# Dense products one unit ahead in the opening turn of the two max phases, another order at the end of the second phase, and the split of m in four pieces

## The chip, the cores and the metric

One core of a Trainium2 chip runs the whole kernel as one launch. The metric is the device time of that launch in microseconds. Times of the profile are microseconds from the first instruction unless marked ns.

## The reference

12500 nodes with 96 features and 200000 edges sorted by destination go through two graph networks, each with a residual and a layer norm. The first network sums edge messages per destination, the second takes twice a maximum over the rows of the sources:

```
h = relu(edge_attr @ W1.T + b1);  w = h @ W2.T + b2
agg = segment_sum(w * x[src], dst)
x = layernorm(x + relu(x @ Ws.T + bs + agg @ Wn.T + bn))
for n in (1, 2):                        # on h = x the first time
    m = relu(h @ Wp_n + bp_n)
    agg = segment_max(m[src], dst)      # 0 where a node has no edge
    h = h @ Ws_n + agg @ Wn_n + b_n
    if n == 1: h = relu(h)
    h = h / max(norm(h), 1e-12)
x = layernorm(x + h)
```

## The kernel before, in words

There are three phases: `ph` 0 is the edge network with the segment sum, `ph` 1 and 2 are the two max phases. The edges lie in 112 batches of 1792 (128 partitions by 14). A max phase has 14 turns `J` of 8 batches each. Four of the eight batches are **gathered**: GpSimd issues 14 indirect DMAs for each into one of four slots of `ring` (`gpsimd_program`, L1455), VectorE runs a maximum along the rows of each partition (`steps`, L2337), and TensorE picks the last row of each run with one-hot products (`extract`: a transpose at L1649, then 28 matmuls at L1653, which wait for `rows_ready`, the signal of `sum_up` of the batch before, L2363). The other four batches are **dense**: their rows are found by multiplying the whole table `m`, kept in SBUF as three bf16 parts in `m3_sb`, with 0/1 masks `a_sb` (`dense`, L1637, six matmuls of 512 columns for each of 49 cells); VectorE folds each cell into `acc` with a maximum (`cells`, L2324). A cell goes into one of four PSUM banks, so `dense` can be at most four cells ahead of `cells`: it waits for `cell_done`. What is doubled within the four dense batches comes by 12 more gathers per turn into `x_ring` (L1465) and is worked off in the next turn (`x_turn`, `x_turn_back`, `x_extract`, `x_carry`).

A turn is five units `u`: 0 to 3 for the gathered batches, and U = 4. Each engine has its own straight program `body_max(J, u)`, in which the order is written by hand: the 49 cells are cut into four parts per unit (3, 3, 2, 2 in units 0 to 3; 2, 2, 2, 3 in unit 4), and other work stands between the parts. In unit `u` an engine handles the extraction of batch `u - 1`. The dense part of unit 0 of turn 0 is done in the tail of the phase before (`begun_before`).

Masks: SyncE loads rows of `low_tab` (`load_low`, L1298, three buffers); ScalarE makes the near mask of a chunk of four cells (`near_mask`, L1913 and L1915) and for chunks 0, 3, 6, 9 also the far one (`far_mask_too`, L1921 and L1923); VectorE makes the other far masks (`far_mask`, L2164). They are made three chunks ahead.

Nodes: the sums of a turn's seven blocks of nodes are finished in the turn after. TensorE turns and multiplies them in units 3 and 4 (`sums_turned` L1488, `sums_used` L1495, `nodes_turned` L1503, `nodes_used` L1510). In phase 1 `nodes_used` has two banks only: it makes four blocks, waits for `half_copied` (ScalarE's copies, L1847 and L1853), then makes three. A phase starts its gathers when the last turn's `m` is stored (`m_stored`, L1218). `m` is also split into three bf16 parts on VectorE for the table of the next phase: `splits`, four linked instructions over 128 x 672 elements, two turns late, in unit 1 of phase 1, between `end_hots` and the last cell part.

The tail of a phase works off the last turn: `x_turn` to `x_carry`, the rows stored one after another (L1197), the sums loaded (`load_sums`, L1200), the nodes finished and stored, with the first dense unit of the next phase between them.

Of the kernel before, what the change touches and what calls it, by code (L numbers as in the profile page):

```python
# [7 lines left out]
ALU = mybir.AluOpType  # L8
# [905 lines left out]
def build_by_batch(nc, ctx, bounds_f, bounds_i, bounds_ready, fits, regular, regular_ready, src, dst, nxt, prv, far, near,  # L914
# [219 lines left out]
    def begun_before(J, u):  # L1134

        return is_int(J, 0) and u == 0
# [21 lines left out]
    def sync_program(sp):  # L1158
# [28 lines left out]
        for ph in range(3):  # L1187
# [138 lines left out]

            def body_max(J, u):
# [40 lines left out]
            def tail():  # L1368
                if ph == 0:
                    store_rows(BNB - 1, rows_out[:, 1, :])  # L1370
                else:
                    load_nodes(BNC - 1)
                    if ph == 1:
                        sp.wait_ge(m3_stored, 16 * (node_base + BNC - 2) + 16)
                        next_parts(3)
# [5 lines left out]
                if ph == 0:  # L1381
# [89 lines left out]
    def tensor_program(pe):  # L1471
# [9 lines left out]
        for ph in range(3):  # L1481
# [24 lines left out]
            def nodes_used(j):  # L1506
                pe.wait_ge(nodeT_copied, j + (node_base + 1))
                for c in range(b_size(j)):
# [3 lines left out]
                    if ph == 1 and c == 3:  # L1512
# [101 lines left out]
            def dense(J, u, part, of=ph):  # L1614
# [3 lines left out]
                for cell in cells_of(u, part):  # L1618
# [21 lines left out]
                    mm.then_inc(cell_ready, 1)  # L1640

# [71 lines left out]
            def body_max(J, u):  # L1713
                later, n = not is_int(J, 0), J * U + turn * U + u
                b = J * K + u
                parts = not begun_before(J, u)
                if parts:
                    dense(J, u, 0)
# [4 lines left out]
                if parts:  # L1723
                    dense(J, u, 1)
# [6 lines left out]
                if parts:  # L1731
                    dense(J, u, 2)
# [7 lines left out]
                if parts:  # L1740
                    dense(J, u, 3)
# [4 lines left out]
                if u == U and later and ph == 1:  # L1746
                    nodes_used(J - 1)
# [49 lines left out]
    def scalar_program(act):  # L1797
# [3 lines left out]
        for ph in range(3):  # L1801
# [135 lines left out]

            def copy_held(n):
# [18 lines left out]
            def body_max(J, u):  # L1957
                later, n = not is_int(J, 0), J * U + turn * U + u
                if not begun_before(J, u):
                    near_masks(J, u, 0)  # L1960
# [8 lines left out]
                if not begun_before(J, u):  # L1969
                    near_masks(J, u, 1)  # L1970
# [4 lines left out]
                if u < U:  # L1975
                    if not begun_before(J, u):
                        near_masks(J, u, 2)
# [711 lines left out]
```

## Time and profile before

| what | value |
|---|---|
| median of 3 runs | 4821.93 us (4805.47, 4821.93, 4891.45) |
| profiled execution, own time | 4853.69 us |
| its span | 4851.9 us |
| mean granted clock of TensorE | 0.805 |
| TensorE / VectorE / GpSimd busy | 92% / 72% / 72% |
| gathers of phase 1 begin / of phase 2 begin | 2061.21 / 3485.29 us |

The profiled execution stands 31.8 us over the median of the runs and 37.8 us under the slowest. Phase 0 lies ahead of 2061.21, phase 1 up to 3485.29, phase 2 behind that.

### The profile page before, as it was taken

How to read it: one execution, taken by the hardware profiler on the slowest of the kernel's cores; microseconds unless marked ns; L12 is line 12 of the kernel's file. 1: busy time of each engine (PE TensorE's matmuls, PEld its weight loads, DVE VectorE, ACT ScalarE, POOL GpSimd, SP SyncE). 2: the span in 40 equal slices, each digit the busy share in tenths (PEclk: the TensorE clock that was granted, in tenths of full speed). 3: DMA queues.
4: the chain of work that ended last, by engine and by line, in shares of the span. 5: the costliest groups of instructions: out<-in, count | busy, mean ns of one | idle time of the engine just before them, and what ended most of it. 6: DMA issues, size and time to landing. Idle time of an engine off the chain costs nothing.

```text
span 4851.9 us, 77695 instructions
## 1 busy us (share of the span) xinstructions
PE 4473.7 (92%) x24213; PEld 3449.0 (71%) x24213; DVE 3489.1 (72%) x8304; ACT 2344.7 (48%) x2431; POOL 3521.4 (73%) x3477
## 2 busy tenths in 40 slices
PE   7999989999988999989999999999799999999996
PEld 6888878888877888756666666666566666666664
DVE  5565555665566566578888888888578888888886
ACT  1122111212111121267767767776477777777673
POOL 7777777777777777377777777775277777777773
PEclk9965555555555555589999999999899999999997
DMA  4655565655565665755556555555455555555563
GB/s 89 67 84 71 77 68 79 79 73 80 74 72 81 81 80 80 128 126 129 129 123 134 131 128 132 129 132 130 138 119 124 127 131 131 126 127 136 120 132 70
DMA packets 606111, 517.67 MB, mean 107 GB/s; under 512 B 329265, under 2 KB 514930, under 8 KB 605282
## 3 DMA queue, kind: packets, MB, share of 16 engines
q1 hardware_dynamic: 494850, 343.34, 33.3%
q0 software_dynamic: 110944, 170.63, 23.6%
q8 instruction: 134, 2.20, 0.2%
q14 instruction: 183, 1.50, 0.1%
HBM read 452.72 MB, written 60.92 MB: 106 GB/s over the span
## 4 chain that ended last, share of the span: by engine, by line
PE 52%; POOL 23%; issue 13%; DVE 5%; ACT 3%; DMA 1%; another core or an unknown queue 1%; SPq 0%; DVEq 0%; POOLq 0%; ACTq 0%
POOL b_ring L1455 20%; PE b_ps L1637 12%; PE b_ps L1535 12%; PE b_ps L1546 11%; PE b_ps L1653 4%; PE b_ps L1526 4%; POOL b_x_ring L1465 3%; PE b_ps L1560 2%; PE b_ps L1510 2%; PE b_ps L1495 1%; PE b_ps L1550 1%; PE b_ps L1698 1%; PE b_ps L1497 1%; DVE b_ring L2337 1%
## 5 line engine op out<-in xcount | busy, mean ns | idle before, releaser
L1455 POOL DMA_INDIRECT b_ring<-b_m_tab,b_src_idx x1568 | 1681.6, 1072 | 663.1 <-issue 543.8
L1637 PE MATMUL b_ps<-b_a_sb,b_m_sb 128*96 128x512 bf16 x8232 | 1890.8, 384 | 89.5 <-DVE b_acc L2324 71.7
L1435 POOL DMA_INDIRECT b_ring<-x_rows,b_src_idx x1563 | 1498.3, 959 | 493.5 <-issue 471.1
L1637 PEld LDWEIGHTS b_ps<-b_a_sb,b_m_sb 128*96 128x96 bf16 x8232 | 1007.3, 125 | 798.5 <-DVE b_acc L2324 88.9
L2324 DVE TENSOR_TENSOR b_acc<-b_ps,b_acc 96x512 f32<-96x512 f32 x1316 | 899.7, 684 | 302.1 <-PE b_ps L1637 249.1
L1535 PEld LDWEIGHTS b_ps<-b_w2a_sb,b_hT 97*128 97x128 f32 x3126 | 682.8, 318 | 254.9 <-issue 185.2
L1535 PE MATMUL b_ps<-b_w2a_sb,b_hT 97*128 97x96 f32 x3126 | 752.8, 415 | 74.7 <-DVE b_ring L2184 40.1
L1546 PE MATMUL b_ps<-b_ring,b_hot 128*128 128x96 f32 x3126 | 729.1, 408 | 6.7 <-issue 6.6
L1915 ACT ACTIVATE b_a_sb<-b_a_sb,b_one_col 128x2048 bf16<-128x2048 bf16 (+1 forms) x364 | 692.9, 1904 | 11.8
L1913 ACT ACTIVATE b_a_sb<-b_low_in,b_minus_low 128x2048 bf16<-128x2048 bf16 (+1 forms) x364 | 689.7, 1895 | 15.5 <-PE b_ps L1637 12.8
L1546 PEld LDWEIGHTS b_ps<-b_ring,b_hot 128*128 128x128 f32 x3126 | 689.2, 320 | 7.8 <-issue 7.5
L2184 DVE TENSOR_TENSOR b_ring<-b_ps,b_ring 128x384 f32<-128x384 f32 (+1 forms) x447 | 224.5, 503 | 442.7 <-PE b_ps L1535 318.2
L2337 DVE SCALAR_TENSOR_TENSOR b_ring<-b_ring,b_keep 128x96 f32<-128x96 f32 x1456 | 463.9, 319 | 104.3 <-DMA b_ring<-b_m_tab,b_src_idx 63.1
L1862 ACT ACTIVATE b_hT<-b_ps,b_b_sb 96x512 f32<-96x512 f32 (+1 forms) x447 | 245.1, 624 | 564.1 <-PE b_ps L1526 538.4
L1465 POOL DMA_INDIRECT b_x_ring<-b_m_tab,b_x_idx x336 | 340.2, 1013 | 113.7 <-issue 101.8
L1653 PE MATMUL b_ps<-b_ring,b_hot 128*128 128x96 f32 x3136 | 408.2, 293 | 0.2 <-DVE b_rows_out L2363 0.2
L1653 PEld LDWEIGHTS b_ps<-b_ring,b_hot 128*128 128x128 f32 x3136 | 397.8, 209 | 10.7 <-issue 0.6
L1870 ACT ACTIVATE b_rows_out<-b_ps 128x96 f32<-128x96 f32 x112 | 28.1, 250 | 729.0 <-PE b_ps L1550 509.3
L2074 DVE TENSOR_TENSOR b_hot<-b_iota,b_end_rel 128x896 f32<-128x896 f32 x224 | 243.5, 1087 | 0.0
L1526 PE MATMUL b_ps<-b_ea_sb,b_w1r_sb 17*96 17x512 f32 (+1 forms) x894 | 217.8, 962 | 19.4 <-DVE b_scratch L2232 7.6
L2074 DVE TENSOR_TENSOR b_hot<-b_ps,b_rel 128x1792 f32<-128x1792 f32 x112 | 225.6, 2014 | 0.0
L1940 ACT ACTIVATE b_held_in<-b_ps 128x96 f32<-128x96 f32 x112 | 28.0, 250 | 407.0 <-PE b_ps L1659 407.0
(182 smaller groups left out, 4173.9 us busy)
## 6 DMA issues: line engine op xcount, KB each, us to landing
b_low_in<-b_low_tab SPq DMA_DIRECT2D x336, 512.0 KB
b_ea_sb<-b_ea SPq DMA_DIRECT2D x112, 256.0 KB
b_ring<-b_m_tab,b_src_idx POOLq DMA_INDIRECT x1568
b_ring<-x_rows,b_src_idx POOLq DMA_INDIRECT x1563
b_agg<-b_agg_tab SPq DMA_DIRECT2D x42, 336.0 KB
b_m_tab<-b_m_out SPq DMA_DIRECT2D x28, 504.0 KB
b_agg_tab<-b_rows_out SPq DMA_DIRECT2D x224, 48.0 KB
b_m_tab<-b_m_sb SPq DMA_DIRECT2D x28, 336.0 KB
```

The lines of the kernel that those rows point to most:

```text
L1435: pool.indirect_dma_start(ring[:, s, t, :], None, x_rows, bass.IndirectOffsetOnAxis(src_idx[:, s, t:t + 1], 0)).then_inc(gathered0[s][t // ...
L1455: pool.indirect_dma_start(ring[:, u, t, :], None, m_tab[ph - 1], bass.IndirectOffsetOnAxis(src_idx[:, u, t:t + 1], 0)).then_inc(gathered1[ ...
L1465: pool.indirect_dma_start(x_ring[:, t, :], None, m_tab[ph - 1], bass.IndirectOffsetOnAxis(x_idx[:, t:t + 1], 0)).then_inc(x_gathered, 16)
L1535: mm = nc.tensor.matmul(ps_w[g % 2][:, i * D:(i + 1) * D], hT[:, g, i * P:(i + 1) * P], w2a_sb[:, :], start=True, stop=True)
L1546: mm = nc.tensor.matmul(ps_sum[:, 0:D], hot[:, q, t, :], ring[:, s, t, :], start=t == 0, stop=is_int(b, 0) and t == b_steps(b) - 1)
L1637: mm = nc.tensor.matmul(ps_cell[cell_bank(cell)][0:D, :].rearrange("p (s n) -> p s n", s=ND), m3_sb[:, j, part3, :], a_sb[:, g % ABUF, h, ...
L1653: mm = nc.tensor.matmul(ps_agg[:, 0:D], hot[:, 0, t, :], ring[:, u, t, :], start=t == 0, stop=t == BG - 1)
L1913: nc.scalar.activation(to, low_in[:, g % LBUF, :, 0:n], ACT.Abs, bias=minus_low[:, 0:1]).then_inc(distance_ready, 1)
L1915: nc.scalar.activation(to, to, ACT.Relu, bias=one_col[:, 0:1], scale=-1.0).then_inc(near_made, 1)
L2074: return v.tensor_tensor(to, iota[:, 0:P].unsqueeze(1).to_broadcast([P, g, P]), at.unsqueeze(2).to_broadcast([P, g, P]), ALU.is_equal)
L2324: v.tensor_tensor(acc_end[:, :] if cell == CELLS - 1 else acc[:, :], of, acc[:, :], ALU.max).then_inc(cell_done, 1)
L2337: v.scalar_tensor_tensor(ring[:, u, t, :], ring[:, u, t - 1, :], keep[:, J * K + u, t:t + 1], ring[:, u, t, :], ALU.mult, ALU.max).then_in ...
```

## The change

1. **Opening turn** (both max phases): in turn 0 each unit does the dense part of the unit after it (`dense_unit`), on TensorE, ScalarE and VectorE; unit 4 of turn 0 has none. The order of cells and masks among themselves stays.
2. **Split of m** (phase 1): the four instructions stand at four places: behind `end_hots` and behind the last `steps` of unit 1, and the same in unit 2. The store of the parts goes from unit 2 to unit 3 on SyncE.
3. **`nodes_used` in unit 4** (phase 1): the first four blocks come behind two of the three cells of the last dense part, the other three behind the third cell; the wait for `half_copied` stands between.
4. **End of phase 1**: three mask jobs of the last unit (`far_mask_too(182)`, `near_mask(183)`, `near_mask(184)`) go to ScalarE's tail, three `load_low` and one load of a part of `m3_sb` go behind `load_sums` on SyncE, and `load_places(0)`, `load_runs(0)` with the waits ahead of them go from the last unit to behind `store_nodes(BNC - 1)`.

```diff
-    def begun_before(J, u):
-        return is_int(J, 0) and u == 0
+    def dense_unit(J, u):
+        return u + 1 if is_int(J, 0) else u
...
 # SyncE, body_max
-                for p in unit_chunks(u):
-                    g = (J + turn) * CHUNKS + p + ABUF + LBUF
-                    if g < 2 * BT * CHUNKS:
-                        load_low(g)
+                if not (last and ph == 1 and u == U):
+                    load_ahead(J, u)
...
-                if u == 2 and ph == 1 and not (is_int(J, 0) or is_int(J, 1)):
+                if u == U - 1 and ph == 1 and not (is_int(J, 0) or is_int(J, 1)):
                     store_parts(J - 2)
                 if u == U:
-                    if more:
+                    if more and not (last and ph == 1):
                         sp.wait_ge(x_gathered, J * (16 * ND * XT) + 16 * ND * XT * (turn + 1))
                         load_places(ahead)
...
 # SyncE, tail
                     load_nodes(BNC - 1)
-                    if ph == 1:
-                        sp.wait_ge(m3_stored, 16 * (node_base + BNC - 2) + 16)
-                        next_parts(3)
                     for i in range(ND):
                         store_rows(BNB - ND + i, rows_x[:, i, :])
...
+                if ph == 1:
+                    sp.wait_ge(m3_stored, 16 * (node_base + BNC - 2) + 16)
+                    next_parts(3)
+                    load_ahead(BT - 1, U)
                 if ph < 2:
                     store_parts(BNC - 2)
                 store_nodes(BNC - 1)
+                if ph == 1:
+                    load_places(0)
+                    load_runs(0)
...
 # TensorE
+            def dense_now(J, u, part):
+                if dense_unit(J, u) <= U:
+                    dense(J, dense_unit(J, u), part)
...
-                if parts:
-                    dense(J, u, 3)
+                if u == U and later and ph == 1:
+                    dense(J, u, 3, ph, 0, 2)
+                    nodes_used(J - 1, 0, 4)
+                    dense(J, u, 3, ph, 2, None)
+                    nodes_used(J - 1, 4, None)
+                else:
+                    dense_now(J, u, 3)
...
-                if u == U and later and ph == 1:
-                    nodes_used(J - 1)
...
 # ScalarE, body_max, unit 4
                     nodes_turned(J - 1)
-                    near_masks(J, u, 2)
+                    if not is_int(J, BT - 1):
+                        masks_now(J, u, 2)
                     nodes_used(J - 1)
...
-                if not begun_before(J, u):
-                    near_masks(J, u, 3)
+                if not (ph == 1 and is_int(J, BT - 1) and u == U):
+                    masks_now(J, u, 3)
...
 # ScalarE, tail
                     x_ends(BT - 1)
+                if ph == 1:
+                    far_mask_too(BT * CHUNKS)
+                    near_mask(BT * CHUNKS + 1)
                 sums_turned(BNC - 1)
+                if ph == 1:
+                    near_mask(BT * CHUNKS + 2)
...
 # VectorE, body_max, units 0 to 3
                     end_hots(J, u, b, 1)
                     if u == 1 and ph == 1 and J > 1:
-                        splits(J - 2)
+                        split_high(J - 2)
+                    if u == 2 and ph == 1 and J > 1:
+                        split_middle(J - 2)
...
-                if not begun_before(J, u):
-                    cells(J, u, 3)
+                cells_now(J, u, 3)
                 if u < U:
                     steps(J, u, n, 3)
+                    if u == 1 and ph == 1 and J > 1:
+                        split_rest(J - 2)
+                    if u == 2 and ph == 1 and J > 1:
+                        split_low(J - 2)
```

`masks_now` and `cells_now` are to `near_masks` and `cells` what `dense_now` is to `dense`. `split_high`, `split_rest`, `split_middle`, `split_low` are the four instructions of `splits`, each with the wait for the one before it ahead of it.

## Rows read from the trace of the kernel before

**Rows 1.** The page: shares of the chain that ended last; the costliest group.

```profile
PE 52%; POOL 23%; issue 13%; DVE 5%; ACT 3%; DMA 1%; another core or an unknown queue 1%; SPq 0%; DVEq 0%; POOLq 0%; ACTq 0%
...
L1455 POOL DMA_INDIRECT b_ring<-b_m_tab,b_src_idx x1568 | 1681.6, 1072 | 663.1 <-issue 543.8
```

**Rows 2.** Waits, 2260 to 3400 (phase 1): total us, times, longest.

```profile
PE b_ps L1637 <- DVE b_acc L2324: 34.2, 12, 3.1
...
PE b_ps L1510 <- ACT b_self_out L1853: 16.5, 11, 1.5
...
POOL b_x_ring L1465 <- PE b_ps L1698: 11.9, 2, 6.6
```

**Rows 3.** Waits, 3484 to 4850 (phase 2), GpSimd.

```profile
POOL b_ring L1455 <- issue: 238.6, 783, 0.3
```

**Rows 4.** TensorE's timeline in one turn of phase 1, its gaps in brackets.

```profile
2680.82 5.34 PE L1637 MATMUL b_ps<-b_a_sb,b_m_sb 128*96 128x512 bf16 x24
2689.01 1.82 PE L1637 MATMUL b_ps<-b_a_sb,b_m_sb 128*96 128x512 bf16 x6 [2.85 <-DVE b_acc L2324]
...
2691.31 5.99 PE L1653 MATMUL b_ps<-b_ring,b_hot 128*128 128x96 f32 x28
...
2710.47 3.26 PE L1653 MATMUL b_ps<-b_ring,b_hot 128*128 128x96 f32 x28
```

**Rows 5.** VectorE's timeline of the same turn, around the split.

```profile
2684.85 0.84 DVE L2278 CAST b_m_out<-b_m_sb 128x672 bf16<-128x672 f32 x1
...
2688.28 1.47 DVE L2324 TENSOR_TENSOR b_acc<-b_ps,b_acc 96x512 f32<-96x512 f32 x2
...
2690.91 0.25 DVE L2363 TENSOR_TENSOR b_rows_out<-b_ps,b_head_add 128x96 f32<-128x96 f32 x1
```

**Rows 6.** ScalarE's timeline of the same turn, unit 4.

```profile
2738.95 2.00 ACT L1921 ACTIVATE b_a_sb<-b_low_in,b_minus_far 128x2048 bf16<-128x2048 bf16 x1
...
2742.89 0.71 ACT L1847 ACTIVATE b_m_sb<-b_ps,b_zero_col 128x192 f32<-128x192 f32 x2
```

**Rows 7.** TensorE's timeline in turn 2 of phase 1.

```profile
2297.91 3.34 PE L1653 MATMUL b_ps<-b_ring,b_hot 128*128 128x96 f32 x28
```

**Rows 8.** TensorE's timeline in phase 2, two extractions behind short gaps.

```profile
4499.42 0.32 PE L1649 MATMUL b_ps<-b_ident,b_ring 128*96 128x128 f32 x1 [1.58 <-DVE b_ring L2337]
4499.67 3.34 PE L1653 MATMUL b_ps<-b_ring,b_hot 128*128 128x96 f32 x28
...
4592.97 0.32 PE L1649 MATMUL b_ps<-b_ident,b_ring 128*96 128x128 f32 x1 [1.50 <-DVE b_ring L2337]
4593.23 4.93 PE L1653 MATMUL b_ps<-b_ring,b_hot 128*128 128x96 f32 x28
```

**Rows 9.** TensorE's timeline, opening of phase 1.

```profile
2235.31 0.31 PE L1649 MATMUL b_ps<-b_ident,b_ring 128*96 128x128 f32 x1 [1.86 <-DVE b_ring L2337]
```

**Rows 10.** The chain that ended last, 2040 to 2260.

```profile
2229.14 5.41 DMA b_ring<-b_m_tab,b_src_idx
```

**Rows 11.** GpSimd's timeline, last gather of phase 1.

```profile
3365.98 0.94 POOL L1465 DMA_INDIRECT b_x_ring<-b_m_tab,b_x_idx  x1 [0.30 <-issue]
```

**Rows 12.** Timeline of all engines, end of phase 1.

```profile
3429.12 12.07 SPq L1298 DMA_DIRECT2D b_low_in<-b_low_tab  x3
...
3433.09 2.77 PE L1677 MATMUL b_ps<-b_ident,b_x_ring 128*96 128x128 f32 x12 [1.19 <-ACT b_self_out L1853]
...
3442.05 0.90 PE L1693 MATMUL b_ps<-b_ident,b_acc_end 96*128 96x96 f32 x4 [3.75 <-ACT b_x_ring L1949]
...
3463.74 1.73 PE L1488 MATMUL b_ps<-b_ident,b_agg 128*96 128x128 f32 x7 [5.45 <-DMA b_agg<-b_agg_tab]
```

**Rows 13.** The chain that ended last, 3390 to 3600.

```profile
3450.02 4.91 DMA b_agg_tab<-b_rows_x
...
3456.85 1.51 DMA b_agg_tab<-b_rows_x
```

**Rows 14.** GpSimd's timeline beside the split, phase 1.

```profile
2689.49 1.74 POOL L1455 DMA_INDIRECT b_ring<-b_m_tab,b_src_idx  x1 [0.30 <-issue]
```

More of the change, by code:

```diff
@@ L1325, in load_runs, with load_ahead @@
                                  ).then_inc(xrel_loaded, 16)
+            def load_ahead(J, u):
+                for p in unit_chunks(u):
+                    g = (J + turn) * CHUNKS + p + ABUF + LBUF
+                    if g < 2 * BT * CHUNKS:
+                        load_low(g)
             def body_max(J, u):
@@ L1504, in nodes_turned, with nodes_used @@
                 mm.then_inc(nodeT_ready, 1)
-            def nodes_used(j):
+            def nodes_used(j, first=0, last=None):
                 pe.wait_ge(nodeT_copied, j + (node_base + 1))
-                for c in range(b_size(j)):
+                if first:
+                    pe.wait_ge(half_copied, j + 1)
+                for c in range(b_size(j))[first:last]:
                     at = c if ph == 0 else c % 4
@@ L1511, in nodes_used @@
                                           nodeT[:, c * P:(c + 1) * P], wpsa_sb[:, ph, :], start=True, stop=True)
-                    if ph == 1 and c == 3:
+                    if ph == 1 and c == 3 and last is None:
                         mm.then_inc(ms_ready, 1)
@@ L1612, in body_sums, with dense @@
                     low_parts(d)
-            def dense(J, u, part, of=ph):
+            def dense(J, u, part, of=ph, first=0, last=None):
                 turn = (of - 1) * BT
                 unit = J * CELLS + turn * CELLS
-                for cell in cells_of(u, part):
+                for cell in cells_of(u, part)[first:last]:
                     if cell == CELLS - 1:
@@ L1715, in body_max @@
                 b = J * K + u
-                parts = not begun_before(J, u)
-                if parts:
-                    dense(J, u, 0)
+                dense_now(J, u, 0)
                 if u:
@@ L1722, in body_max @@
                     x_turn(J - 1)
-                if parts:
-                    dense(J, u, 1)
+                dense_now(J, u, 1)
                 if u:
@@ L1730, in body_max @@
                     sums_turned(J - 1)
-                if parts:
-                    dense(J, u, 2)
+                dense_now(J, u, 2)
                 if u:
@@ L1936, in near_masks, with masks_now @@
                         near_mask(g)
+            def masks_now(J, u, part):
+                if dense_unit(J, u) <= U:
+                    near_masks(J, dense_unit(J, u), part)
             def copy_held(n):
@@ L1968, in body_max @@
                     sums_turned(J - 1)
-                if not begun_before(J, u):
-                    near_masks(J, u, 1)
+                masks_now(J, u, 1)
                 if u:
@@ L2327, in cells, with cells_now @@
                         far_mask(g)
+            def cells_now(J, u, part):
+                if dense_unit(J, u) <= U:
+                    cells(J, dense_unit(J, u), part)
             def steps(J, u, n, g):
@@ L2425, in body_max @@
                     x_carries(J - 1, ND)
-                if not begun_before(J, u):
-                    cells(J, u, 0)
+                cells_now(J, u, 0)
                 if u:
@@ L2435, in body_max @@
                     node_first(J - 1)
-                if not begun_before(J, u):
-                    cells(J, u, 1)
+                cells_now(J, u, 1)
                 if u == 0:
@@ L2446, in body_max @@
                     x_keeps(J)
-                if not begun_before(J, u):
-                    cells(J, u, 2)
+                cells_now(J, u, 2)
                 if u == 0 and later:
```

40 lines of the change are left out of this document (23 added, 17 removed).

## The prediction

> **What bounds the kernel now.** I read the page first, then the waits, the timelines and the chain of waits. The chain gives TensorE 52% of the span and GpSimd 23% [rows 1]: the bound changes by phase. Phase 0 is not touched. In phase 2 GpSimd waits for nothing: its 783 gaps come to 238.6 us, at most 0.3 each [rows 3], so the gathers run as a gapless queue from 3485.29 to the end, and the end moves only if that start moves. In phase 1 the same queue was held up by TensorE twice only, for 11.9 us in all [rows 2], and its last gather was issued at 3365.98 [rows 11]; TensorE is what ends late, for it starts to turn the last turn's rows at 3433.09 [rows 12]. TensorE's own gaps in phase 1 are two per turn: 34.2 us in 12 waits for VectorE's `acc`, 16.5 us in 11 waits for ScalarE's copies of half the nodes [rows 2].
>
> **The split of m, the main term.** Before, in turns 2 to 13: the four pieces begin at 2684.85, and only behind them does `cells` go on, at 2688.28 [rows 5], which makes 3.43 or 0.86 a piece. TensorE has put four cells ahead into its banks at 2680.82 + 5.34 = 2686.16 and waits 2.85 until 2689.01 [rows 4]. The extraction behind it begins at 2691.31 and takes 5.99 instead of the 3.26 of the next one (2710.47) [rows 4] or the 3.34 of [rows 7]: the granted clock has fallen from 2.4 to 1.2 GHz. The time from 2686.16 to the next extraction's start is 24.3. Without gap and fall it would be one cell (5.34 / 4 = 1.33), the transpose (0.26) and what lies between the two starts less the slow part, 19.16 - (5.99 - 3.34) = 16.5: 18.1. So the split costs 6.2 a turn where the clock falls (9 of the 12 turns by the extraction's length), about 4.9 in two turns with an extraction near 4.2, and 3.3 in the one of [rows 7], where it stayed at 3.34. All of it: 9 x 6.2 + 2 x 4.9 + 3.3 = 69 us. That is the upper bound.
>
> After, I lay the same instructions in the new order from 2684.85 on. The first piece takes 0.86; the two cells and the far mask behind it 2.1; TensorE's fifth cell may go after the first of them, at 2686.4: gap 0.2. The last `steps` end near 2688.4, where the transpose can go: gap 0.5. Then comes the second piece ahead of `sum_up`, 0.25 [rows 5], and the 28 matmuls wait for `sum_up`: 2689.4, gap 0.65. Queued behind each piece on VectorE are thus `cells` (TensorE waits for it) or `sum_up` (the extraction waits for it). The extraction starts 1.9 earlier than the old 2691.31. In unit 2 the third and fourth piece do the same to a unit that had no gap before: with the clock kept, TensorE is ready for the extraction at 2706.2 and `sum_up` ends at 2706.9, against the old 2710.47. So 3.5 is won per slow turn, 2 in the two middling ones, 0.8 in the fast one: 9 x 3.5 + 2 x 2 + 0.8 = 36 us. The clock is the unsettled part. Gaps of 1.3 to 1.6 ahead of an extraction stand seven times in phase 2; [rows 8] are one that cost nothing (1.58, then 3.34) and one of the two that did (1.50, then 4.93). The new gaps sum to 1.4 in pieces, so I take 2 in 7: then 2.65 is lost, of which 1.1 comes back since VectorE catches up, 12 x 2/7 x 1.55 = 5. **Net 31 us.** Bounds: 36 - 12 x 1.55 = 17 with a fall every turn, 69 with no gap left. I take 31 because the pieces still stand in front of the two things TensorE waits for. On SyncE the store of the parts moves one unit on; its next reader is a phase away: nothing.
>
> By the Trainium skill, page TensorE: Matmul & The Clock Gate, section on what the clock gate does, the clock falls after an idle stretch of a free-running monitor, not with every gap. [Rows 8] agree in that like gaps end either way; read strictly, gaps in pieces would never cost it, and the term would be 36 instead of 31.
>
> **`nodes_used` in two halves.** 1.5 us of TensorE per turn look free to take [rows 2], but the wait ends with ScalarE, and ScalarE is busy with the far mask from 2738.95 and only starts the first half's copies at 2742.89 [rows 6]. TensorE fills the gap with a cell it would otherwise have done ahead of it; the second half starts when it did. **0 us** in turns 2 to 12; bounds 0 and 11 x 3 = 33 us, were the gap and the slow clock behind it both gone. If ScalarE were late elsewhere, `x_turn` would wait.
>
> **Opening turn, phase 1.** TensorE's ten cells of unit 1 fill the wait for the first gathers, and unit 4 is short of nine. But the gathers pace this stretch: at 2235.31, unit 3 of turn 1, TensorE again waits 1.86 for them [rows 9], and the chain there is a gather in flight, 5.41 [rows 10]. Whatever is won before that is given back there, since by then the same work is done in both orders. **0 us**; bounds -3 and +5 (the low loads share the DMA engines with that gather; unhidden, one load in its way would be of the size 5.41 less the 1.51 of a small transfer [rows 13]). ScalarE's masks keep up, being made three chunks ahead. If that cover failed, ten cells at 1.3 would be late, 13 us, once per phase. **Opening turn, phase 2**: the gather queue does not wait for any of it: 0, or the 13 us if the queue had to wait for a ring slot, which it never did [rows 3].
>
> **End of phase 1.** ScalarE no longer makes three mask jobs there (two instructions of 2 us each): the copies of `x_ring` don't wait (3.75 at 3442.05), the copies of the nodes come at once (1.50 and 1.19 of TensorE's waits go) [rows 2, 12]: 6.4 us up to the rows of the last batches. SyncE is no longer stuck in three `load_low` (12.07 from 3429.12) nor in seven loads of places and runs, so the first row store, which took 4.91 where the others take 1.51 [rows 13], should cost 1.51: 3.4 more. The stores are four in a row, then the sums; they landed for 3463.74 [rows 12], behind a gap of 5.45. TensorE's first dense cells of phase 2 cover some of the earlier landing but not more. With the last landing a little faster, **11 us**; bounds 4 (the sums share the DMA engines with a part of the table and two low loads, now issued right behind them) and 14.5 (also the clock kept high). The masks moved into ScalarE's tail run beside the wait for the rows and beside VectorE's first node steps; uncovered, each would cost 4. The loads now behind `store_nodes` are not wanted until 56 gathers have gone, 56 x (0.94 + 0.30) = 69 us. From 3474 instead of 3485 on, phase 2 runs as before.
>
> **Sum.** 31 + 0 + 0 + 11 = 42 us of 4853.69, that is 4811.7 for the profiled execution; it stands 31.8 over the median, which gives **4780 us**, 0.9% faster.
>
> **Rivals.** (a) *The gather queue becomes the bound of phase 1*: all 69 us go, and the nodes' wait too, up to the queue. Its last gather would end at 3366.9 - 11.9 = 3355.0, and its rows land 5.4 later: phase 1 can lose 3433.1 - 3360.4 = 73 us, with the end 84: 4738. For it: VectorE has gaps in unit 3 it could use. Against: each piece stands ahead of something TensorE needs. (b) *The stall only moves*: gaps and falls in units 1 and 2 add up to what they were; only the end wins: 4811. For it: two places now instead of one. Against: a slow extraction gives VectorE time. (c) *Slower*: a gather takes 0.94 when alone [rows 11] and 1072 ns in the mean [rows 1], since some are stretched, as to 1.74 beside the split's unit [rows 14]. If the opening turn, which shifts VectorE's fast copies and masks against the queue, brought one more such stretch (0.8) to each of the five units of the 14 turns of phase 2, that costs 14 x 5 x 0.8 = 56 us on the bound: 4822 - 42 + 56 = 4836. It decides from 42 / 56 = three quarters of such a stretch per unit on. Against: VectorE follows the gathers, so that the phase between them is the same after the opening. (d) *The opening turn really shortens phase 1*, by about 10 us: 4770, inside my range.
>
> The Trainium skill, SBUF — State Buffer, section on the two separate sides, says that VectorE's two-port copies lock GpSimd out of writing descriptors. That is (c)'s mechanism; the stretched gathers [rows 14] agree, and the rule doesn't say that more of them collide.
>
> **How the numbers follow.** Forecast 0.60, (a) 0.12, (b) 0.16, (c) 0.07, (d) 0.05. The runs of before lie 16.5 us apart between the middle and the lowest, so a median of a few runs may be off by that much, and two per cent is about what a measurement of this kernel can tell from no change. Range: the forecast's own bounds give 4822 - 69 - 14.5 = 4738 to 4822 - 17 - 4 = 4801; (b) and the scatter reach 4825. I take 4742 to 4825, leaving out (c) and half of (a). Faster by over 2% is below 4725.5: no case alone, 0.04 with scatter; slower by over 2% is above 4918: 0.02.
>
> **What would show it.** In the waits of phase 1, TensorE on `acc` falls from 34.2 to under 8 us, and waits for `rows_out` and `ring` of about 20 us in all appear at the extractions; the wait for ScalarE's copies stays near 1.5 per turn but the last. The extraction of unit 1 takes 3.3 in most turns. In the opening the 10 us gap is filled and a gap of several us comes in unit 4 or turn 1; the wait near 2235 stays. At the end of phase 1 the gap of 3.75 is gone and the distance from the last turn's transposes (3433.09) to the first gather (3485.29), 52.2, is near 44. Phase 2 from its first gather to the end stays 1366.6. The prediction is wrong if pieces and `sum_up` fall so that the clock still drops each turn, or if the phase 2 distance changes.

## The result and the profile after

The changed kernel takes 4786.2 us in the median of 13 runs against 4838.2 for 13 runs of the kernel before: a ratio of 0.990, 95% interval [0.987, 0.992]. Measured once more later, the same pair gave 0.990 [0.986, 0.994]. The profiled execution took 4795.8 us, with a span of 4794.0 against 4851.9 and a granted clock of 0.814 against 0.805. The forecast was 4780, 0.9% faster; 1.0% was measured.

I read the page first. The chain that ended last has moved in part from TensorE to GpSimd: 44% and 28%, where [rows 1] have 52% and 23%.

```profile
PE 44%; POOL 28%; issue 14%; DVE 7%; ACT 3%; another core or an unknown queue 2%; DMA 1%; DVEq 0%; POOLq 0%; ACTq 0%; SPq 0%
```

The waits of phase 1, 2260 to 3400, total us, times, longest:

```profile
PE b_ps L1521 <- ACT b_self_out L1868: 17.5, 11, 1.6
PE b_ps L1669 <- DVE b_rows_out L2407: 17.1, 24, 0.7
...
PE b_ps L1665 <- DVE b_ring L2381: 6.5, 12, 0.6
...
PE b_ps L1648 <- DVE b_acc L2363: 0.3, 2, 0.2
```

The 34.2 us on `acc` of [rows 2] are 0.3; 23.6 us in small waits at the extractions have come up; the wait for ScalarE's copies is as it was (16.5 before). GpSimd no longer waits for TensorE at all. TensorE's timeline of one turn, which answers to [rows 4]:

```profile
2673.03 1.50 PE L1648 MATMUL b_ps<-b_a_sb,b_m_sb 128*96 128x512 bf16 x6 [0.16 <-DVE b_acc L2363]
2675.06 0.31 PE L1665 MATMUL b_ps<-b_ident,b_ring 128*96 128x128 f32 x1 [0.54 <-DVE b_ring L2381]
2676.09 3.34 PE L1669 MATMUL b_ps<-b_ring,b_hot 128*128 128x96 f32 x28 [0.71 <-DVE b_rows_out L2407]
...
2693.81 3.34 PE L1669 MATMUL b_ps<-b_ring,b_hot 128*128 128x96 f32 x28 [0.71 <-DVE b_rows_out L2407]
...
2711.33 3.26 PE L1669 MATMUL b_ps<-b_ring,b_hot 128*128 128x96 f32 x28
```

The gap of 2.85 is now 0.16 + 0.54 + 0.71 in unit 1 and 0.71 in unit 2, and the extraction of unit 1 takes 3.34, not 5.99. In the 12 turns with a split it is slow once (4.72), and in the second trace of this kernel never.

Something else is in the same timeline, at ScalarE's copies in unit 4. The first fence is the kernel before, the second the changed one:

```profile
2744.10 1.77 PE L1510 MATMUL b_ps<-b_wpsa_sb,b_nodeT 97*128 97x192 f32 x6 [1.50 <-ACT b_self_out L1853]
2745.66 5.25 PE L1637 MATMUL b_ps<-b_a_sb,b_m_sb 128*96 128x512 bf16 x18
```

```profile
2727.60 1.21 PE L1521 MATMUL b_ps<-b_wpsa_sb,b_nodeT 97*128 97x192 f32 x6 [1.59 <-ACT b_self_out L1868]
2728.65 4.05 PE L1648 MATMUL b_ps<-b_a_sb,b_m_sb 128*96 128x512 bf16 x18
```

The wait is about the same size, but the clock no longer falls behind it. The two groups take 7.02 us in this turn before and 5.26 after. Before, it was so slow in ten of turns 1 to 13; after, it is 5.26 in all of turns 1 to 12, and turn 13 has no such wait. The prediction did not have that.

The end of phase 1, which answers to [rows 12, 13] (TensorE and SyncE's queue):

```profile
3388.84 1.49 PE L1693 MATMUL b_ps<-b_ident,b_x_ring 128*96 128x128 f32 x12 [1.19 <-ACT b_self_out L1868]
...
3394.99 0.90 PE L1709 MATMUL b_ps<-b_ident,b_acc_end 96*128 96x96 f32 x4 [0.50 <-ACT b_x_ring L1969]
...
3404.02 9.98 PE L1648 MATMUL b_ps<-b_a_sb,b_m_sb 128*96 128x512 bf16 x36 [0.62 <-DVE b_rows_x L2433]
3413.83 0.93 PE L1497 MATMUL b_ps<-b_ident,b_agg 128*96 128x128 f32 x7
```

```profile
3401.93 6.03 SPq L1197 DMA_DIRECT2D b_agg_tab<-b_rows_x  x4
3409.14 0.40 SPq L1200 DMA_DIRECT2D b_agg<-b_agg_tab  x1
```

The gap of 3.75 is 0.50 and the 5.45 ahead of the sums' transposes is gone, but the 1.19 at the first row is still there. The transposes begin when TensorE is through with its dense cells. These 36 matmuls took 7.97 before:

```profile
3450.32 7.97 PE L1637 MATMUL b_ps<-b_a_sb,b_m_sb 128*96 128x512 bf16 x36 [0.62 <-DVE b_rows_x L2389]
```

In the changed kernel they take 9.98, since the granted clock is 0.59 up to 3409 and 1.00 only behind that.

Of the waits of the opening, 2040 to 2260, first before, then changed, and then the place of [rows 9] in the changed kernel:

```profile
PE b_ps L1649 <- DVE b_ring L2337: 17.4, 5, 10.2
```

```profile
PE b_ps L1648 <- DVE b_acc L2363: 7.4, 3, 3.8
...
PE b_ps L1665 <- DVE b_ring L2381: 4.6, 4, 2.0
```

```profile
2240.90 0.27 PE L1665 MATMUL b_ps<-b_ident,b_ring 128*96 128x128 f32 x1
```

The gap of 10.2 is filled, smaller ones on `acc` come up, and the one of 1.86 is gone. Waits for ScalarE's masks go from 6.7 to 4.8.

**Where the time went, by stage.** All kernels of this study can be cut at the same points of TensorE's and GpSimd's timelines: the first gather of phase 1 (A), the wait for ScalarE's copies in turn 1 (B) and in turn 12 (C), the last turn's `x_ring` transposes (D), the first gather of phase 2 (E), the end of the span. For the kernel before that is 2061.21, 2253.45, 3331.23, 3433.09, 3485.29 and 4851.9; for the changed one 2069.18, 2257.28, 3292.19, 3388.84, 3435.01 and 4794.0. The table has the differences in us, and the ratio to the kernel before. The rows below the second are the experiments of the next section.

| kernel | to A | A-B opening | B-C 11 turns | C-D | D-E end | A-E phase 1 | phase 2 | ratio |
|---|---|---|---|---|---|---|---|---|
| before | 2061.2 | 192.2 | 1077.8 | 101.9 | 52.2 | 1424.1 | 1366.6 | 1 |
| changed | 2069.2 | 188.1 | 1034.9 | 96.7 | 46.2 | 1365.8 | 1359.0 | 0.990 |
| changed, again | 2075.6 | 188.9 | 1034.5 | 94.9 | 46.2 | 1364.4 | 1365.8 | 0.990 |
| lead alone | 2044.5 | 187.6 | 1078.9 | 101.9 | 52.1 | 1420.5 | 1363.5 | 1.001 |
| split alone | 2061.2 | 190.1 | 1044.4 | 98.7 | 52.9 | 1386.0 | 1366.7 | 0.993 |
| nodes alone | 2069.8 | 192.0 | 1049.7 | 98.0 | 54.4 | 1394.1 | 1369.0 | 0.993 |
| end alone | 2079.9 | 191.4 | 1082.2 | 101.2 | 45.4 | 1420.2 | 1370.8 | 1.000 |
| changed, nodes undone | 2057.4 | 189.2 | 1047.7 | 96.1 | 45.6 | 1378.7 | 1366.2 | 0.995 |
| changed, sum first | 2072.3 | 188.7 | 1018.4 | 95.2 | 44.8 | 1347.1 | 1360.3 | 0.985 |
| the same, again | 2060.2 | 187.6 | 1018.5 | 95.4 | 45.6 | 1347.0 | 1362.4 | 0.986 |
| sum first, no lead | 2076.3 | 191.6 | 1018.5 | 93.7 | 44.9 | 1348.7 | 1363.7 | 0.986 |
| changed, mask on VectorE | 2047.8 | A-D 1341.8 | | | 46.2 | 1388.0 | 1367.8 | 0.994 |
| both | 2045.9 | A-D 1340.9 | | | 44.2 | 1385.0 | 1367.6 | 0.994 |
| sum first, copies first | 2082.1 | A-D 1377.3 | | | 46.2 | 1423.5 | 1363.7 | 1.003 |

Phase 1 lost 58.3 us. Phase 0, which no kernel here touches, lies anywhere between 2044 and 2082, and phase 2 between 1359 and 1371. That drift, not the change, is most of the scatter of the runs. So phase 2's 7.6 us less in the first trace aren't the change's (1365.8 in the second). Where a kernel was traced twice, the 11 turns agree within 0.5 us and phase 1 within 1.5. Both of those are kernels in which the clock hardly falls in the turns. The kernels in which it does have one trace each: before, lead alone and end alone have the same program in these turns and took 1077.8, 1078.9 and 1082.2, so differences of some 4 us between such kernels are scatter.

### The profile page after: what moved, and what is told of

Read it like the earlier page. It is cut to its first block, busy times and chain, and to the rows that moved or that the text cites. A ratio compares the mean times of both kernels' runs of the same rounds, so it can differ in the third digit from the quotient of the medians.

```text
span 4794.0 us, 77709 instructions
## 1 busy us (share of the span) xinstructions
PE 4404.4 (92%) x24213; PEld 3375.8 (70%) x24213; DVE 3484.1 (73%) x8304; ACT 2346.9 (49%) x2431; POOL 3530.1 (74%) x3477
## 4 chain that ended last, share of the span: by engine, by line
PE 44%; POOL 28%; issue 14%; DVE 7%; ACT 3%; another core or an unknown queue 2%; DMA 1%; DVEq 0%; POOLq 0%; ACTq 0%; SPq 0%
POOL b_ring L1464 19%; PE b_ps L1648 11%; PE b_ps L1546 9%; PE b_ps L1557 8%; POOL b_ring L1444 6%; PE b_ps L1669 4%; POOL b_x_ring L1474 3%; PE b_ps L1537 3%; PE b_ps L1521 1%; PE b_ps L1571 1%; DVE b_ring L2381 1%; PE b_ps L1504 1%; DVE b_hot L2097 1%; PE b_ps L1714 1%
## 5 line engine op out<-in xcount | busy, mean ns | idle before, releaser
L1546 PEld LDWEIGHTS b_ps<-b_w2a_sb,b_hT 97*128 97x128 f32 x3126 | 671.7, 313 | 280.0 <-issue 196.4
L1546 PE MATMUL b_ps<-b_w2a_sb,b_hT 97*128 97x96 f32 x3126 | 741.4, 410 | 101.6 <-DVE b_ring L2207 78.8
L1557 PE MATMUL b_ps<-b_ring,b_hot 128*128 128x96 f32 x3126 | 717.5, 402 | 8.5 <-issue 8.2
L1557 PEld LDWEIGHTS b_ps<-b_ring,b_hot 128*128 128x128 f32 x3126 | 677.1, 314 | 8.6 <-issue 8.0
L1669 PE MATMUL b_ps<-b_ring,b_hot 128*128 128x96 f32 x3136 | 381.5, 281 | 17.1 <-DVE b_rows_out L2407 17.1
L1669 PEld LDWEIGHTS b_ps<-b_ring,b_hot 128*128 128x128 f32 x3136 | 370.6, 197 | 29.3 <-issue 21.4
L1938 ACT ACTIVATE b_a_sb<-b_a_sb,b_one_col 128x2048 bf16<-128x2048 bf16 x111 | 222.2, 2002 | 3.6
```

Source lines behind the costliest of these rows:

```text
L1546: mm = nc.tensor.matmul(ps_w[g % 2][:, i * D:(i + 1) * D], hT[:, g, i * P:(i + 1) * P], w2a_sb[:, :], start=True, stop=True)
L1557: mm = nc.tensor.matmul(ps_sum[:, 0:D], hot[:, q, t, :], ring[:, s, t, :], start=t == 0, stop=is_int(b, 0) and t == b_steps(b) - 1)
L1669: mm = nc.tensor.matmul(ps_agg[:, 0:D], hot[:, 0, t, :], ring[:, u, t, :], start=t == 0, stop=t == BG - 1)
```

## The experiments

### One part at a time

Four kernels, each the kernel before with one of the four parts. The lead: `dense_unit` as in the change, all else as before (the line with a minus is how the kernels without the lead write the old order).

```diff
-        return u if not (is_int(J, 0) and u == 0) else U + 1
+        return u + 1 if is_int(J, 0) else u
```

> Only the opening turn of the two max phases is changed; split, nodes_used and the end of phase 1 are as before. Theory (the opening gives nothing, since the gathers pace it): ratio to before 1.000, within 0.001; the distance from the first gather of phase 1 to the transpose of unit 3 of turn 1 falls by 2 to 3 us and is given back by the next turn, and each turn keeps its gap of 2.85 before the split's unit. Rival (the lead itself brought the gain of the turns, by setting VectorE and TensorE in another order against each other): phase 1 shorter by 10 us or more, ratio 0.998 or less. Rival (phase 2 became 7.6 us shorter in the changed kernel because of its opening turn): the distance from the first gather of phase 2 to the end is 1359 here too, otherwise 1366.

Measured: 1.001 [0.998, 1.003]. The opening is 4.7 us shorter and the turns 1.1 longer; phase 1 won 3.6. The first rival asked for 10 and falls. Phase 2 took 1363.5, between the rival's two values, so this trace does not settle that.

The split in four pieces (the other two pieces and the store of the parts stand as in the change):

```diff
                     end_hots(J, u, b, 1)
-                    if u == 1 and ph == 1 and J > 1:
-                        splits(J - 2)
+                    if u == 1 and ph == 1 and J > 1:
+                        split_high(J - 2)
+                    if u == 2 and ph == 1 and J > 1:
+                        split_middle(J - 2)
```

> Only the split of m is in four pieces. Theory A (the split brings its own term and the node wait is a matter of the new order of nodes_used): the turns of phase 1 are 30 to 36 us shorter in all, ratio 0.9930, and behind the node wait of about 1.5 us the weight-sized groups stay slow (x6 about 1.75, x18 about 5.25) in most turns. Theory B (the clock at the node wait depended on the gap and slow stretch of the split's unit, earlier in the same turn): the groups behind the node wait are at 1.2 and 4.05 here as well, and the turns are 45 to 50 us shorter, ratio 0.990.

Measured: 0.993 [0.990, 0.996]; B-C is 33.4 us shorter, C-D 3.2. That is the size of theory A, but its slow groups stand in 8 of 13 turns only. Before they stood in 10, so some 3.5 of these 36.6 us are two more turns in which the clock held behind the wait for ScalarE's copies. The extraction of unit 1, behind gaps in pieces, was not slow in any of the 12 turns. These are the two groups behind the wait in turns 1, 4, 5 and 10:

```profile
2251.31 1.73 PE L1516 MATMUL b_ps<-b_wpsa_sb,b_nodeT 97*128 97x192 f32 x6 [1.51 <-ACT b_self_out L1859]
2252.82 5.29 PE L1643 MATMUL b_ps<-b_a_sb,b_m_sb 128*96 128x512 bf16 x18
...
2538.36 2.05 PE L1516 MATMUL b_ps<-b_wpsa_sb,b_nodeT 97*128 97x192 f32 x6 [1.51 <-ACT b_self_out L1859]
2540.21 4.96 PE L1643 MATMUL b_ps<-b_a_sb,b_m_sb 128*96 128x512 bf16 x18
2634.04 1.24 PE L1516 MATMUL b_ps<-b_wpsa_sb,b_nodeT 97*128 97x192 f32 x6 [1.51 <-ACT b_self_out L1859]
2635.12 4.05 PE L1643 MATMUL b_ps<-b_a_sb,b_m_sb 128*96 128x512 bf16 x18
...
3104.31 1.40 PE L1516 MATMUL b_ps<-b_wpsa_sb,b_nodeT 97*128 97x192 f32 x6 [1.51 <-ACT b_self_out L1859]
3105.50 5.62 PE L1643 MATMUL b_ps<-b_a_sb,b_m_sb 128*96 128x512 bf16 x18
```

Turns 1 to 4 take 95.7 us each, alike to a tenth of a microsecond, and the slow part walks through them: the first group takes 1.73, 1.83, 1.94, 2.05 in turns 1 to 4, the sum staying at 7.02. In turns 5 to 9 the clock doesn't fall. From turn 10 on it does again, and walks again. So the same wait costs 1.7 us in one turn and nothing in another, and the rows suggest that this depends on where it lies against something that doesn't follow the program. The Trainium skill, page TensorE: Matmul & The Clock Gate, section "What's actually happening", says that the window in which the clock gate watches TensorE is free-running. The walk agrees with that; no run here shows it directly.

`nodes_used` in two halves around a cell:

```diff
-                if u == U and later and ph == 1:
-                    nodes_used(J - 1)
...
+                if u == U and later and ph == 1:
+                    dense(J, u, 3, ph, 0, 2)
+                    nodes_used(J - 1, 0, 4)
+                    dense(J, u, 3, ph, 2, None)
+                    nodes_used(J - 1, 4, None)
```

> Only nodes_used is cut in two around the last cell of unit 4. Theory A (the order alone keeps the clock high behind the node wait): the groups behind that wait take 1.2 and 4.05 where they took 1.75 and 5.25, 1.2 to 1.7 us in 10 turns, 12 to 17 us in all, ratio 0.997. Theory B (the clock there depended on the split's stall): they stay slow and the ratio is 1.000, within 0.001. The wait itself stays near 1.5 under both.

Measured: 0.993 [0.990, 0.996], twice what theory A had. Theory B falls: the split's stall is all there and yet the groups behind the wait are at 1.21 and 4.05 in every turn.

```profile
2738.05 1.21 PE L1516 MATMUL b_ps<-b_wpsa_sb,b_nodeT 97*128 97x192 f32 x6 [1.60 <-ACT b_self_out L1863]
2739.10 4.05 PE L1643 MATMUL b_ps<-b_a_sb,b_m_sb 128*96 128x512 bf16 x18
...
2782.46 4.20 PE L1664 MATMUL b_ps<-b_ring,b_hot 128*128 128x96 f32 x28
```

The other half of the gain is in the last row: the extraction behind the split's stall takes 4.20 where it took 5.99. With the fall at the nodes gone, the low clock at the split is shorter too: in the 12 turns with a split this extraction takes 3.34 to 4.22, where before nine of them took about 6. Why one fall makes the other longer is not shown, and it isn't a rule from turn to turn: before, one extraction took 5.92 behind a node wait that had kept the clock, and one took 4.23 behind a wait that had not. A turn with both falls took 99.0 us; it takes 95.5 here, 3.5 less, of which 1.76 is at the nodes and 1.8 at the split. With the split alone it takes 95.7 where the clock falls at the nodes and 94.0 where it doesn't, and in the changed kernel 94.05. Alone they win 3.3 and 3.5, together 99.0 - 94.05 = 4.95, so 1.85 is counted twice: about the 1.8 of the last row.

The end of phase 1:

```diff
+                if ph == 1:
+                    far_mask_too(BT * CHUNKS)
+                    near_mask(BT * CHUNKS + 1)
                 sums_turned(BNC - 1)
+                if ph == 1:
+                    near_mask(BT * CHUNKS + 2)
```

(with the guards in `body_max` and SyncE's loads moved as in the change)

> Only the end of phase 1 is reordered. Theory: the distance from the last turn's transposes to the first gather of phase 2 falls from 52.2 to about 46, and another 2 to 3 us go in the last unit ahead of it; ratio 0.998. Rival (phase 2 gets its 7.6 us from the other order of loads and masks at its start): the distance from the first gather of phase 2 to the end is 1359 here, and the ratio 0.9965. Rival (the faster end is lost again in the slow clock of the dense cells there): no shorter than 52, ratio 1.000.

Measured: 1.000 [0.997, 1.004], too coarse for 8 us. The stretch D-E, 45.4 against 52.2, agrees with the changed kernel's 46.2, and so does what ends last, TensorE's cells, slow in part as there:

```profile
3469.10 10.18 PE L1648 MATMUL b_ps<-b_a_sb,b_m_sb 128*96 128x512 bf16 x36 [0.62 <-DVE b_rows_x L2429]
3479.11 0.93 PE L1497 MATMUL b_ps<-b_ident,b_agg 128*96 128x128 f32 x7
```

The second rival isn't borne out (phase 2 at 1370.8), the third falls. Phase 1 as a whole is only 3.9 us shorter, since the 11 turns, in which nothing was changed, took 4.4 more. In sum the four parts alone are worth 3.6 + 38.1 + 30.0 + 3.9 = 75.6 us of phase 1 against 58.3 together. The overlap lies in the turns: split and nodes alone won 33.4 + 28.1 = 61.5 in B-C, all four together 42.9.

### The changed kernel without the new order of nodes_used

```diff
-                    dense(J, u, 3, ph, 0, 2)
-                    nodes_used(J - 1, 0, 4)
-                    dense(J, u, 3, ph, 2, None)
-                    nodes_used(J - 1, 4, None)
+                    nodes_used(J - 1)
...
+                    dense_now(J, u, 3)
```

> The changed kernel with nodes_used in one piece ahead of the last dense part again. Theory A (the new order keeps the clock high behind the node wait of about 1.6 us, and is worth that and no more once the split's stall is gone): the turns of phase 1 are as in the kernel with the split alone, some 95.7 us where the groups behind that wait are slow and 94.0 where they are not, so 7 x 1.7 = 12 us longer than the changed kernel, ratio to before 0.992. Theory B (with the other parts in place the clock stays high without it): turns of 94.05, ratio 0.9895.

Measured: phase 1 is 12.9 us longer than in the changed kernel, with turns of 94.0 and 95.7 mixed; ratio 0.995 [0.992, 0.999]. That is theory A. Over all traces: in the old order (before, lead, split, end, this one) the clock fell behind the wait in 48 of 65 turns (the wait was 1.50, in two last turns 1.26), in the new one (nodes alone, changed twice, sum first twice, sum first without lead) in none of 73. Where in the turn the gap lies can't be all of it, as the new order kept the clock in turns of 95.5, 94.05 and 92.6 us. In the old order 8 small matmuls, the wait and 6 small ones follow each other; in the new one a dense cell stands between the first 8 and the wait. What of this the chip counts was not tried.

### Is TensorE still the bound?

In the changed kernel the queue of gathers never waits, and its last one is issued at 3376.64, 12.2 us ahead of D (9.7 in the second trace); before it was 67.1 ahead. Three kernels ask what the remaining small waits are worth. The first puts `sum_up` ahead of the second and fourth piece and is called sum first from here on:

```diff
-                    if u == 1 and ph == 1 and J > 1:
-                        split_rest(J - 2)
-                    if u == 2 and ph == 1 and J > 1:
-                        split_low(J - 2)
...
                 if 0 < u < U:
                     sum_up(J, n - 1, u - 1)
+                if u == 1 and ph == 1 and J > 1:
+                    split_rest(J - 2)
+                if u == 2 and ph == 1 and J > 1:
+                    split_low(J - 2)
```

> The changed kernel with the second and the fourth piece of the split behind sum_up instead of ahead of it; the waits of 0.71 at the 28 matmuls should go. Theory T (TensorE still sets the length of phase 1): 2 x 0.71 x 12 = 17 us shorter than the changed kernel, ratio to before 0.986. Theory G (the gather queue, which never waits in the changed kernel and gives its last gather at 3376.64, only 12.2 ahead of the last turn's transposes, is the bound within about 6 us): phase 1 at most 6 us shorter, ratio 0.988 to 0.990, and new waits of TensorE for steps, transpose by transpose, take the place of those removed.

Then the far mask of chunk 0 on VectorE:

```diff
-                return g >= ABUF and g % CHUNKS in (0, 3, 6, 9)
+                return g >= ABUF and g % CHUNKS in (3, 6, 9)
```

> The changed kernel with the far mask of chunk 0 of each turn on VectorE instead of ScalarE, so that ScalarE can copy the nodes earlier. Theory T: the node wait of 1.59 per turn goes, 12 x 1.59 = 19 us, ratio to before 0.986. Theory G (the gather queue is the bound, and a mask more on VectorE stretches one more gather per turn by 0.8): 5 us longer to 6 us shorter than the changed kernel, ratio 0.988 to 0.991, with the gathers' mean above that of the changed kernel.

(its two instructions in ScalarE's tail go too). And the two edits together:

> Both of the edits before this one. Theory T: 36 us shorter than the changed kernel, ratio to before 0.982. Theory G: the same as the better of the two alone, at most 6 us shorter, ratio not under 0.988; the last turn's transposes begin about 6 us behind the issue of the last gather, and the gather queue's own length, first to last gather 1307.5 in the changed kernel, sets phase 1.

Measured: sum first 0.985 [0.980, 0.991], phase 1 18.7 us shorter than in the changed kernel, turns of 92.57. That is what theory T said. The mask on VectorE 0.994 [0.991, 0.998], phase 1 22.1 us longer; both 0.994 [0.990, 0.998], phase 1 19.2 us longer than in the changed kernel and 37.9 longer than with sum first. For these two theory G has the bound right and the price wrong: it said 5 us at most, and for both together no loss at all. GpSimd's groups in 2260 to 3300 (busy, mean ns, idle), in the order changed kernel, sum first, mask on VectorE:

```profile
L1464 POOL DMA_INDIRECT b_ring<-b_m_tab,b_src_idx x623 | 678.6, 1089 | 189.9 <-issue 189.9
```

```profile
L1464 POOL DMA_INDIRECT b_ring<-b_m_tab,b_src_idx x632 | 677.5, 1072 | 192.6 <-issue 192.6
```

```profile
L1464 POOL DMA_INDIRECT b_ring<-b_m_tab,b_src_idx x606 | 676.4, 1116 | 184.7 <-issue 184.7
```

The queue's length from its first to its last gather is 1307.5, 1292.9 and 1334.2 us. Theory G took it for fixed. It isn't: VectorE does the same work in the first two kernels and the queue differs by 15 us (1308.5 and 1292.0 in their second traces). The order of VectorE's work against the gathers is all that differs, but which of its instructions stretch them was not tried. And one mask of 0.74 us more per turn made the queue 26.7 longer, 2 us a turn, not 0.8; on top of sum first it was 39.1 longer (1332.0), 2.8 a turn. With it the node wait is indeed gone, but VectorE waits for gathers in flight, and the chain of 2300 to 3300 goes through GpSimd alone:

```profile
DVE b_ring L2380 <- DMA b_ring<-b_m_tab,b_src_idx: 30.0, 31, 3.6
```

```profile
by line: POOL b_ring L1464 64.5%; issue 22.2%; POOL b_x_ring L1474 13.0%; POOLq L1150 0.1%; POOLq L1462 0.1%; POOLq L1461 0.1%; POOLq L1472 0.0%; POOLq L1468 0.0%
```

In the changed kernel that chain has 41.2% at the dense products. Sum first stands at the crossing. TensorE sets the length of its turns, but its trace has one wait of `steps` for a gather, in the last turn (2260 to 3390):

```profile
DVE b_ring L2381 <- DMA b_ring<-b_m_tab,b_src_idx: 2.0, 1, 2.0
```

D comes 9.39 us behind the issue of the last gather there, and again 9.39 in the two other traces with this order (sum first again, sum first without lead), though their openings differ by 4 us. So by the end of the phase it is the queue that sets D, as far as traces without a further edit can tell.

The Trainium skill, SBUF — State Buffer, section on the two separate sides, says that of certain VectorE instructions and GpSimd's, the one that starts first holds the ports they share for its whole length and blocks the other. By that rule alone, as an estimate, a mask of 0.74 would cost the queue at most 0.74; these runs show 2 to 2.8 us per mask, and it isn't shown which gathers bear the rest.

### Sum first again, the node wait once more, and the lead undone

The changed kernel once more, on the chip of the next three:

> The changed kernel once more, on the chip of the three kernels beside it. Every theory: ratio to before 0.990, between 0.987 and 0.993; phase 1 (first gather to first gather of phase 2) within 3 us of 1365.8 in the profiled run, with turns of 94.05.

Measured: 0.990 [0.986, 0.994], phase 1 1364.4.

Sum first once more:

> The changed kernel with sum_up ahead of the second and the fourth piece, once more beside the changed kernel. If its gain is real: turns of 92.6, phase 1 near 1347, ratio to before 0.986, 0.4% under the changed kernel. If its low median was the scatter of six runs: a ratio within 0.001 of the changed kernel's.

Measured: 0.986 [0.982, 0.990], phase 1 1347.0. The gain is real in the traces, 17 to 19 us; the two medians stand 20 us apart (4776.2 and 4796.2), though their intervals overlap. This is the best version, 1.4% under the kernel before, together with the same one without the lead below.

Sum first, with ScalarE's copies ahead of its far mask in unit 4:

```diff
                     nodes_turned(J - 1)
-                    if not is_int(J, BT - 1):
-                        masks_now(J, u, 2)
                     nodes_used(J - 1)
+                    if not is_int(J, BT - 1):
+                        masks_now(J, u, 2)
```

> As the kernel before it, and in unit 4 ScalarE copies the nodes ahead of the far mask of 4 us instead of behind it; VectorE's work is untouched. Theory T (TensorE still sets phase 1, and the wait of 1.6 per turn was for that mask): the wait falls under 0.4, turns of 91.3, phase 1 near 1331, ratio to before 0.983. Theory G (in that kernel the last turn's transposes began 9.4 us behind the issue of the last gather, and 6.6 in the one with a mask more on VectorE, where the queue was the bound): 3 us are to be had, turns of 92.4, ratio 0.986, and TensorE waits for steps instead.

Measured: 1.003 [0.999, 1.006]; phase 1 took 1423.5. Both theories fall. The node wait is gone as planned, but TensorE waits for the mask that was put back:

```profile
PE b_ps L1648 <- ACT b_a_sb L1938: 61.4, 12, 5.1
```

```profile
3067.58 6.71 PE L1648 MATMUL b_ps<-b_a_sb,b_m_sb 128*96 128x512 bf16 x18 [5.12 <-ACT b_a_sb L1938]
```

5.12 of waiting, 2.66 of low clock (6.71 against 4.05), less the 1.6 saved, times 12, is 74 of the 76.4 us by which phase 1 is longer than with sum first. The mask was wanted by the very next cells: this far mask of ScalarE's is not finished three chunks ahead, as I had taken masks to be. The 1.6 us wait was the price of a mask that had to be made there.

Sum first with the opening as before:

> The changed kernel with sum_up first, and the opening turn as before. Theory from the traces (the lead shortened the way from the first gather to the node wait of turn 1 by 4.1 us in the changed kernel and by 4.7 alone, and phase 2 by nothing that is certain): phase 1 is 4 us longer, near 1351, phase 2 within 3 us, ratio to before 0.986 to 0.988. Rival (the opening is repaid by the end of the phase, as the prediction had it): phase 1 near 1347. Rival (phase 2's 7.6 us are the lead's): phase 2 at 1366 instead of 1359.

Measured: 0.986 [0.982, 0.990]. The opening is 3 to 4 us longer (191.6 against 188.7 and 187.6), phase 1 only 1.7, since the last turn took 93.7 instead of 95.2 and 95.4. Phase 2 took 1363.7. So about half of the lead's gain is given back at the end of the phase, where the queue of gathers sets D. The measured 1348.7 lies between the theory's 1351 and the rival's 1347. The rival on phase 2 isn't borne out: 1363.7, against 1360.3 and 1362.4 with the lead.

## Why the prediction held

**Split of m: 31 us.** Alone it won 33.4 + 3.2 = 36.6 up to D, some 3.5 of it at the nodes; on top of the nodes' part, 1049.7 - 1034.9 = 14.8 in the 11 turns. Its mechanism is there point by point: `acc` from 34.2 to 0.3 (I said under 8), small waits of 0.16 + 0.54 + 0.71 and 0.71 against my 0.2 + 0.5 + 0.65 and 0.1 + 0.7, 23.6 us in all where I said about 20. The clock fell behind them in 1 turn of 12, and in none of the 36 of three more traces (the second of this kernel, split alone, nodes undone), where I had 2 in 7. The working has two small slips: by the length of its own rows a middling turn cost 4.4 and the fast one 3.5, where I had 4.9 and 3.3, which makes 68 of the 69.

**`nodes_used`: 0 us, and this step failed.** "TensorE fills the gap with a cell it would otherwise have done ahead of it; the second half starts when it did" was right of the wait (16.5, then 17.5 us) and wrong of the time: the 1.76 us of low clock behind it went in every turn where it had been there. Worth 28.1 in the turns alone and 42.9 - 33.4 = 9.5 on top of the split, inside my bounds of 0 to 33. I had priced the clock with odds at the split and not here, though the same trace had three turns in which it kept high behind the same wait.

**Opening, phase 1: 0 (-3 to +5).** 3 to 5 us are won up to turn 1 and in part given back later; 1.7 to 3.6 stay. "The wait near 2235 stays" was wrong: there is none at 2240.90 in the changed kernel. **Phase 2: 0**, as measured, within its drift.

**End: 11 us (4 to 14.5).** 1.5 of it lay ahead of D. That wait is gone in the changed kernel, but with the end alone, and with the nodes undone, it is 1.26, so it was the new order of `nodes_used` that took it. The rest was to take D-E from 52.2 to near 44; it fell by 6.0 in the changed kernel and 6.8 alone, so the term was mis-sized. I had three gains behind D: 3.75, 1.19 and 3.4 at the stores, 8.3 in all, and 1.2 more for a faster landing that no row priced. The 1.19 did not go, and new waits of 0.98 and three of 0.44 for `x_run` took some of the 3.75. The load of the sums was issued 27.0 us behind D before (3460.08) and 20.3 behind it after (3409.14), 6.7 earlier. If it took the 3.7 of before, an estimate, it landed near 3412.8; TensorE's cells, slow in their first half (9.98 against 7.97), then cost the last 1.0 us up to 3413.83.

**The sum.** B to D lost 48.1 where I had 31 and 1.5 of the end's 11, the opening 4.1 where I had 0, D-E 6.0 where I had 8 to 9.5: 58.3 against 42. The medians differ by 52.0, and by 41.2 the second time, which is as near as traces that scatter by 40 us in phase 0 can say. That 4780 lies 6 us from the measured 4786.2 is in part luck: the three runs of before that I started from had a median of 4821.9, and with ten more it is 4838.2, 16.3 higher, about as much as my 42 was short of 58.3. The rivals: (a) the queue did not bound the changed kernel, but was a few us away (D came 12.2 and 9.7 behind its last issue, and 7.6 where it was the bound), and it took over with the mask on VectorE, with both edits, and at the end of sum first; (b) and (c) did not come about, though (c)'s mechanism, more stretched gathers, is what made the mask on VectorE a loss; (d) was 2 to 4 us where it said 10.

## What to carry to other kernels

A stall is worth its length plus the low clock behind it, and two stalls in a loop can share that second part: price them together, and look in the trace for iterations in which the same stall kept the clock. When one engine's stall is removed, measure how far ahead of it the next queue runs (here 67 us, then 12) before pricing the next edit. A wait is free to take only if the work that stands in its way isn't itself the next thing wanted: look up who reads it first.

## What the runs showed of the hardware

- A wait of 1.5 us ahead of small matmuls cost 1.73 us of low clock in 48 of 65 turns, and one of 1.6 us with a dense cell ahead of it in 0 of 73.
- With the split alone, the place of the fall walks by 0.1 us per turn through otherwise equal turns of 95.7 us, vanishes for five turns, and comes back.
- In the kernel before, a stall of some 2.85 us ahead of the extraction went with a slow one in 11 of 12 turns (4.2 to 6.0 us for 3.3); gaps of 0.16, 0.54 and 0.71 in its place went with a slow one in 1 of 48.
- A queue of 952 indirect gathers took between 1292.0 and 1308.5 us with the same work on VectorE in another order, and 1334.2 and 1332.0 with one mask of 0.74 us more in each turn.
